# Issuing the input-projection weight loads from SyncE alone, and the weight-statistics loads from GpSimd, in a Mamba and ternary-FFN layer on eight cores

## What was changed

All `wch` loads are issued from SyncE, where before the odd-numbered groups were issued from ScalarE. All `wab` loads are issued from GpSimd, where before they were issued from SyncE. Data, buffers, order within the program text and dependences are the same.

```diff
         for mg in range(16):
             wb = mg % 2
-            yield lambda mg=mg, wb=wb: P.op("sync" if mg % 2 == 0 else "scalar",
-                lambda e: e.dma_start(
-                    wch[wb][:].rearrange("part (k c) -> part k c", k=8),
-                    s_winT.ap()[:, mg * 256:(mg + 1) * 256].rearrange(
-                        "(k part) c -> part k c", k=8)),
+            yield lambda mg=mg, wb=wb: P.op("sync", lambda e: e.dma_start(
+                wch[wb][:].rearrange("part (k c) -> part k c", k=8),
+                s_winT.ap()[:, mg * 256:(mg + 1) * 256].rearrange(
+                    "(k part) c -> part k c", k=8)),
                 reads=["swin:%d:0" % k2 for k2 in range(8)],
                 writes=["wch:%d" % wb], dma=True)
...
             for t in range(nt):
                 r, c = t // ncb, t % ncb
                 b = t % 2
-                yield lambda wsrc=wsrc, r=r, c=c, b=b: P.op("sync", lambda e: e.dma_start(
+                yield lambda wsrc=wsrc, r=r, c=c, b=b: P.op("gpsimd", lambda e: e.dma_start(
                     wab[b][:], wsrc.ap()[r * 128:(r + 1) * 128, c * 1024:(c + 1) * 1024]),
                     writes=["wab:%d" % b], dma=True)
```

## The computation

```python
xn = layernorm(x)
# branch 1: selective state-space block, d_inner = 2048, 16 states
xc, res = split(xn @ W_in.T + b_in)            # W_in: 4096 x 1024
u = silu(causal_conv1d(xc, conv_w, k=3) + conv_b)
dlt, Bm, Cm = split(u @ W_x.T, [64, 80])
delta = softplus(dlt @ W_dt.T + b_dt)
dA  = exp(delta[..., None] * -exp(A_log))      # per channel and state
dBu = delta * Bm * u
h_t = dA_t * h_{t-1} + dBu_t                   # restarts every 256 tokens
y = sum_n(h * Cm) * silu(res)
b1 = y @ W_out.T + b_out
# branch 2: ternary-weight FFN, 4096 wide, activations quantised to 8 bits
b2 = bitlinear(silu(bitlinear(xn, w_gate)) * bitlinear(xn, w_up), w_down)
#   bitlinear quantises w to {-1, 0, 1} * mean|w|
out = x + b1 + b2
```

## The kernel as it stood

| | before |
|---|---|
| time, median of 3 (lowest to highest) | 5463.36 us (5455.42 to 5464.93) |
| profiled execution, its time / its span | 5459.32 us / 5457.6 us |
| PE busy | 1697.8 us, 31% |
| DVE busy | 3806.7 us, 70% |
| ACT busy | 1864.2 us, 34% |
| POOL busy | 100.3 us, 2% |
| DMA, mean | 69 GB/s |
| TensorE waiting for `wch` | 427.8 us, 67 waits |

### Its profile

The page is one execution under the profiler, slowest core; times in us unless marked ns, Lnnn a source line. Parts: engine busy times, 40 slices in busy tenths (PEclk is TensorE's granted clock), DMA queues, the critical chain, the costliest instruction groups (busy, mean ns, idle before and its releaser), DMA issues.

```text
span 5457.6 us, 46560 instructions; the slowest of 8 cores (5427.0 to 5457.6 us)
## 1 busy us (share of the span) xinstructions
PE 1697.8 (31%) x7308; PEld 859.2 (16%) x7308; DVE 3806.7 (70%) x10735; ACT 1864.2 (34%) x4106; POOL 100.3 (2%) x156
## 2 busy tenths in 40 slices
PE   0133210411231132105103310411200167776776
PEld 0122100200020021003001200200000023333332
DVE  3414788778868877886887788788888665654332
ACT  2324344234433434343432342243222122223342
POOL 1100000000000000000000000000000000000000
PEclk9985555655565565557556555655555588998998
DMA  7431103300320231033001200300100133320665
GB/s 252 147 79 43 31 0 100 85 20 13 123 70 0 69 101 35 0 100 112 1 0 54 58 0 0 92 21 0 47 0 0 66 114 105 114 94 23 205 216 180
DMA packets 311052, 378.37 MB, mean 69 GB/s; under 512 B 15522, under 2 KB 253218, under 8 KB 308644
## 3 DMA queue, kind: packets, MB, share of 16 engines
q1 hardware_dynamic: 229796, 283.12, 17.2%
q10 hardware_dynamic: 68288, 46.14, 2.9%
q0 software_dynamic: 12672, 46.15, 2.4%
HBM read 329.22 MB, written 46.14 MB: 69 GB/s over the span
## 4 chain that ended last, share of the span: by engine, by line
DVE 33%; DMA 21%; PE 17%; issue 17%; ACT 11%; DVEq 1%; SPq 0%; ACTq 0%; POOL 0%; POOLq 0%
DVE hbuf L677 10%; DMA wch<-s_winT 7%; DVE dbub L670 5%; PE psI L510 4%; ACT dAb L661 4%; DVE ypb L699 4%; DMA wdqt<-s_wdq 3%; DVE ypb L695 3%; PE psBC L640 2%; DMA s_wdq<-wdstg 2%; PE psP L1119 2%; PE psBC L647 2%; DMA wo_buf<-s_woutT 2%; DVE yA L702 2%; DVE pa L691 1%
## 5 line engine op out<-in xcount | busy, mean ns | idle before, releaser
L677 DVE TENSOR_TENSOR_SCAN hbuf<-dAb,dbub 128x256 bf16<-128x256 bf16 x2048 | 1404.9, 686 | 379.8 <-ACT dAb L661 379.3
L661 ACT ACTIVATE dAb<-delta_t,alneg 128x256 bf16<-128x256 bf16 x2048 | 903.8, 500 | 27.1 <-DVE hbuf L677 24.5
L640 PE MATMUL psBC<-shstB,ones 1*128 1x256 f32 x256 | 143.2, 658 | 1863.0 <-DVE shstB L637 1863.0
L651 ACT ACTIVATE Bsb<-psBC 128x256 bf16<-128x256 f32 x128 | 49.2, 384 | 1826.4 <-PE psBC L647 1781.8
L670 DVE TENSOR_TENSOR dbub<-du_t,Bsb 128x256 bf16<-128x256 bf16 x2048 | 585.5, 286 | 6.0 <-ACT Bsb L651 2.4
L510 PE MATMUL psI<-xnsc,wch 128*128 128x256 bf16 x2048 | 387.2, 371 | 427.8 <-DMA wch<-s_winT 427.8
L702 DVE TENSOR_TENSOR yA<-yA,ypb 128x256 f32<-128x256 f32 x1024 | 435.3, 425 | 109.5 <-DVE ypb L699 4.5
L640 PEld LDWEIGHTS psBC<-shstB,ones 1*128 1x128 f32 x256 | 59.8, 289 | 1918.8 <-issue 1918.8
L510 PEld LDWEIGHTS psI<-xnsc,wch 128*128 128x128 bf16 x2048 | 259.7, 131 | 553.1 <-issue 461.5
L699 DVE TENSOR_TENSOR ypb<-ypb,pa 128x256 bf16<-128x256 bf16 x896 | 261.8, 292 | 95.5 <-DVE ypb L695 3.2
L695 DVE TENSOR_TENSOR ypb<-hbuf,Csb 128x256 bf16<-128x256 bf16 x1024 | 274.9, 268 | 0.0
(11 more groups left out here) (153 smaller groups left out, 3386.6 us busy)
## 6 DMA issues: line engine op xcount, KB each, us to landing
wdqt<-s_wdq SPq DMA_DIRECT2D x64, 1024.0 KB, 6.8
wch<-s_winT SPq DMA_DIRECT2D x64, 512.0 KB, 5.4
wch<-s_winT ACTq DMA_DIRECT2D x64, 512.0 KB, 6.0
wo_buf<-s_woutT SPq DMA_DIRECT2D x64, 512.0 KB, 4.6
wab<-wgT SPq DMA_DIRECT2D x32, 512.0 KB, 4.1
wab<-wuT SPq DMA_DIRECT2D x32, 512.0 KB, 4.1
wab<-wdT SPq DMA_DIRECT2D x32, 512.0 KB, 4.2
wqf<-wgT SPq DMA_DIRECT2D x64, 256.0 KB, 3.5
```

The lines of the kernel that those rows point to most:

```text
L640: P.op("tensor", lambda t, bk=bk: t.matmul(psBC[bk][:, 0:CH], ones2[64:65, 0:128], shstB[64:65, :], start=True, stop=True), reads=["shB", ...
L661: P.op("scalar", lambda s, q=q, n=n, b=b: s.activation(dAb[b][:], delta_t[p][:, q * CH:(q + 1) * CH], AF.Exp, bias=0.0, scale=alneg[:, q * ...
L677: P.op("vector", lambda v, b=b, b3=b3: v.tensor_tensor_scan(hbuf[b3][:], dAb[b][:], dbub[b3][:], 0.0, ALU.mult, ALU.add), reads=["dA:%d" % ...
```

## Forecast, written ahead of the run

The prediction took VectorE to set the scan phase's pace, except where projection stages keep it waiting for dAb, behind psI and wch. 5463 - 132 (112 under scans, 20 ahead of the loop) + 7 = 5338 us, range 5275 to 5415.

## Measured

The edit saved 4.2% of the run time.

| | before | after |
|---|---|---|
| time, median (lowest to highest) | 5463.47 us (5446.22 to 5469.93), 8 runs | 5234.25 us (5223.49 to 5242.91), 8 runs |
| ratio to before, 95% interval | | 0.9584 (0.957 to 0.9598) |
| span of the profiled execution's slowest core | 5457.6 us (core 0) | 5234.6 us (core 6) |
| TensorE waiting for `wch` | 427.8 us | 147.5 us |

What follows compares the result with a forecast made beforehand.

Steps and rivals of the forecast that it cites:

- the late start: Input projection: ScalarE's queue issues each odd wch load only behind the previous group's eviction, so a long-free buffer fills late.
- the new time of a pair of groups: Input projection: with both loads on SyncE a pair takes about 9.1 us instead of 11.8, 170 us at most over 64 pairs.
- The load: Input projection: 6.1 us for a wch load, counted in the new time of a pair.
- The matmuls: Input projection: 2.7 us for a group's 16 matmuls, counted in the new time of a pair.
- Ahead of the loop: Input-projection stage before the loop, where no scan covers anything: 20 us saved.
- In the seven stages under the scans: Projection stages woven into scans: 2 us saved a pair over 56 pairs, 112 us.
- The argument that VectorE can use only part of what TensorE gains: Scans: they wait only 380 us for dAb against TensorE's 428 for wch, unevenly, so not all the gain reaches the end.
- The weight-statistics loads: wab loads under the scans: issue from GpSimd may add a microsecond each, mostly harmless; 7 us charged.
- The strongest way to the other side: wab loads: GpSimd descriptors double landing to 8.2 us, ScalarE falls 125 us behind, about 5500 us; chance of slower 0.06.

## Looking back

### Why the prediction was right in kind and too small

**Main cause: the odd weight loads started too late, and together with the next even ones.** The input projection loads its weights in 16 groups through two buffers. In the kernel before, the issue of every odd-numbered load stood in ScalarE's in-order program behind the evictions of the group before. It therefore left together with the next even load, and TensorE stood over 6 us before every second group. Moving only these loads to SyncE took the kernel from 5460.4 to 5218.1 us, 242 us. With them left on ScalarE but one group earlier in its program the kernel took 5227.6 us. So the place in the program is what counts, not the engine. The whole change gained 229 us, as its other half costs about 15. The prediction named the late start, and it is shown.

**How the 242 us divide.** With all these loads on SyncE but each odd one again held until the last of those evictions had ended, the kernel took 5378.5 us: 160 us are the price of that late start. The other 82 us are the price of an even load that starts ahead of the odd one: sending the even load of that moment out first, from ScalarE, took the kernel back to 5458.2 us. The prediction did not have this second part at all. The odd load landed in 4.1 us as the first of two and in 5.4 us as the second. In the kernel before itself the odd load left 0.6 us sooner after the last matmul (0.17 against 0.75 us) and landed later (about 6 us), so there the late start weighs less and the second load more. An estimate, from 0.6 us over 64 pairs, is that some 40 us change sides, which makes it about 120 us each. The Trainium skill, "DMA: Bandwidth & Descriptors", section "Issuing engines are not separate DMA queues", says that DMAs issued from different engines end on the same 16 DMA engines and interleave. The trace agrees: 5.4 and 6.1 us to land for two that start together on two queues, 4.1 for one that starts 0.5 us ahead of the other.

**The step that failed: the new time of a pair of groups, put at 9.1 us.** The forecast took a load of 6.1 us and 2.7 us for a group's matmuls from the trace of the kernel before, and added the issue. It got 2.7 us less than the 11.8 us of before. The stage ahead of the loop shows 6.4 us a pair instead. Two terms were mis-sized:

- The load. 6.1 us was the landing of a load that had another started 0.1 us ahead of it. With the change the loads start 3.2 us apart and land in 4.2 us: 1.9 us a pair.
- The matmuls. 2.7 us for 16 was half of a 5.4 us run that followed a 6.4 us pause and began at the lower granted clock (0.50 in its first 2 us, 1.00 in its last 1.3 us). With pauses near 1.3 us the clock stays at 2.4 GHz and 16 matmuls take 1.91 us: 0.8 us a pair.

9.1 less 1.9 less 0.8 is 6.4, the measured figure. Both terms had been read in a rhythm that the change was to end.

**Ahead of the loop: forecast 20 us, measured 49.** The stretch from the first to the last input-projection matmul fell from 102.5 to 53.2 us on core 0, its granted clock rising from 0.72 to 1.00. No scan covers this stage: the first scan starts 44 us earlier (486.0 and 441.9 us), though the stage itself began 5 us later.

**In the seven stages under the scans: forecast 112 us (2 us a pair), measured 178.** On core 0 VectorE's wait for the decay factors (`dAb`), which ScalarE makes only after its evictions, fell from 379.3 to 201.2 us, 3.2 us a pair over 56 pairs. The argument that VectorE can use only part of what TensorE gains held: the projection stages became 30 us shorter each (107.2 to 77.0), 3.8 us a pair, and VectorE got 25 us of it. The forecast had passed on 2 us of 2.7, a share of 0.74 where 0.85 was measured; what was too small in the main was the 2.7. 178 and 49 make 227 us, beside 229 between the medians. The two agree in part by chance: core 0's own span fell by 246 us, of which about 12 lie behind the last scan.

**The weight-statistics loads: forecast +7 us, measured about +15.** With only these moved to GpSimd the kernel took 5474.8 us against 5460.4, ratio 1.0028 (1.0017 to 1.0039). The sign was right. The mechanism was a microsecond more for each load from GpSimd, mostly hidden, and that is not what happened: counted from the issue, a load lands as soon as before (median 3.8 us, 4.1 before). GpSimd issues it 0.55 us after ScalarE has let go of the buffer, where SyncE took 0.13 us. ScalarE then waits 74 us for these loads instead of 61, and it is not hidden: VectorE's wait for the decay factors rose from 380 to 403 us, the median of the eight cores. In the changed kernel it is 202 us, and 188 us with these loads back on SyncE. Why GpSimd issues later is not shown. This half of the change loses, and without it the kernel is at 5218 us.

**The strongest way to the other side** was that descriptors made by GpSimd would double the landing and give 5500 us. The landing of 3.8 us rules that out.

### What to carry to other kernels

On an engine that executes in order, a DMA issue starts no earlier than the instruction before it. Put the issue where its buffer comes free, ahead of work that depends on the matmuls in between, or on a queue with nothing else to do. Where two loads must leave together, let the one that is needed first start first. When sizing such a repair, do not take load and matmul times from the bad rhythm: here loads that left together landed late, and matmuls after a long pause ran at the lower clock, so both terms shrank with the pause. Change one queue at a time; here one half of the change won 242 us and the other lost about 15.

### What the runs showed of the hardware that was not expected

- Two 512 KB loads started within 0.1 us of each other on two hardware queues landed in 5.4 and 6.1 us. Started 0.5 to 0.6 us apart, the first landed in 4.1 to 4.3 us and the second in 5.2 to 5.4, on one queue and on two alike. Whether the load that is needed first also starts first is worth 82 us here.
- With a pause of over 6 us before each run of matmuls the granted clock was 0.72 on average over the stage ahead of the loop, and with pauses of 5.0 to 5.6 us it was 0.74; with pauses of 0.8 to 1.4 us it was 1.00. The time of the same 2048 matmuls of this line over the whole kernel fell from 387 to 315 us.
- Loads of 512 KB issued from GpSimd took no longer from issue to landing than from SyncE (3.8 against 4.1 us), but the issue came 0.55 us after the buffer was free instead of 0.13 us, and 96 such loads made the kernel about 15 us slower.
